# A quantized attention on one core: raw projections in a new order, shifted fp32 queries, and copies and dummy matmuls moved

## What was changed

- The raw projections run as q, k of half 0, values of half 0, then stack, q, k and values of half 1. The small copy of the first stack goes from VectorE to ScalarE; VectorE reduces a half of q or k in one instruction instead of two.
- The queries stay fp32 in `qr`: ScalarE scales them and adds a shift, and TensorE reads their low 16 bits as fp16 (the integer plus 1536). A second matmul per block, with `minus_tile` of -1536 in place of the queries, subtracts the offset. So the scores have 192 matmuls instead of 96, and VectorE's bf16 copy is gone.
- GpSimd scales and shifts the normalised input and the values, for which ScalarE had three passes; ScalarE takes the shift off with a bias where it lays the values out (now before the scores are scaled, not after the exponentials) and where it copies the transposed input.
- The units and floors of the scales are computed on GpSimd instead of VectorE.
- `hold_clock` is called in eight new places, and with other counts in two.
- In the last feed-forward the copy of the second half's stack comes after the fourth gelu instead of the fifth.

```diff
@@ task_list
-    t += raw("aT", 0) + raw("aq", 0) + raw("ak", 0) + raw("aT", 1) + [("av", 0), ("av", 1)]
-    t += raw("aq", 1) + raw("ak", 1) + [("av", 2), ("av", 3)] + red("xn") + red("qkv")
+    t += raw("aT", 0) + raw("aq", 0) + raw("ak", 0) + [("av", 0), ("av", 1)]
+    t += raw("aT", 1) + raw("aq", 1) + raw("ak", 1) + [("av", 2), ("av", 3)] + red("xn") + red("qkv")
@@ GpSimd
+            pool.wait_ge(s["scale_ready"], 1)
+            link(pool.tensor_scalar(sca[:, 4:7], sca[:, 36:39], sca[:, 0:1], None, ALU.mult))
+            pool.tensor_scalar(sca[:, 14:15], sca[:, 4:5], sca[:, 5:6], DH ** -0.5, ALU.mult, ALU.mult)
+            link(pool.tensor_scalar(sca[:, 17:18], sca[:, 9:10], sca[:, 10:11], sca[:, 2:3], ALU.mult, ALU.mult))
+            pool.tensor_scalar(sca[:, 33:34], sca[:, 17:18], TINY * DH ** 0.5, sca[:, 2:3], ALU.mult,
+                               ALU.mult).then_inc(s["units_ready"], 1)
+            pool.wait_ge(s["ki_ready"], 2)
+            pool.wait_ge(s["xscale_ready"], 1)
+            pool.tensor_scalar(xn[:, :, :], xn[:, :, :], sca[:, 12:13], SHIFT, ALU.mult, ALU.add).then_inc(s["xi_ready"], 1)
+            pool.tensor_scalar(vr[:, :, :], vr[:, :, :], sca[:, 11:12], SHIFT, ALU.mult, ALU.add).then_inc(s["v16_ready"], 1)
             pool.wait_ge(s["scale_ready"], 2)
@@ ScalarE
             normalised_stack(0)
...
+            bank = full(act, "aT", 0, 1)
+            act.activation(xt[:, 0, half(0)], bank[:, 0:HALF // 2].bitcast(F16), ACT.Copy).then_inc(s["aT1_ready"], 1)
+            second_input(2)
+            raw_features("aq", qr, 0)
+            second_input(3)
+            raw_features("ak", kr, 0)
+            raw_values(0)
+            normalised_stack(1)
+            raw_values(1)
+            raw_features("aq", qr, 1)
+            raw_features("ak", kr, 1)
+            raw_values(2)
+            raw_values(3)
             table(ACT.Exp)
 
             act.wait_ge(s["scale_ready"], 1)
             for h in range(HALVES):
-                act.activation(q16[:, :, half(h)], qr[:, :, half(h)], ACT.Identity,
-                               scale=sca[0:CH, 9:10]).then_inc(s["q16_ready"], 1)
+                act.activation(qr[:, :, half(h)], qr[:, :, half(h)], ACT.Identity, bias=magic[0:CH, :],
+                               scale=sca[0:CH, 9:10]).then_inc(s["q32_ready"], 1)
             for i in range(HEADS):
                 bank = full(act, "as", i // PAIRS, i % PAIRS)
                 act.activation(S[:, i, :], bank[:, :], ACT.Copy).then_inc(s["s_raw"], 1)
 
-            act.wait_ge(s["xscale_ready"], 1)
-            act.activation(xi16, xn[:, :, :], ACT.Identity, scale=sca[:, 12:13]).then_inc(s["xi16_ready"], 1)
-            act.wait_ge(s["xi16_ready"], 1)
-            act.activation(xi, xi16, ACT.Copy).then_inc(s["xi_ready"], 1)
-            act.activation(v16, vr[:, :, :], ACT.Identity, scale=sca[:, 11:12]).then_inc(s["v16_ready"], 1)
+            act.wait_ge(s["vdi_zero"], 1)
+            act.wait_ge(s["v16_ready"], 1)
+            src = vr[:, :, :].rearrange("p t (g j d) -> p t g j d", g=PAIRS, j=2)
+            dst = vdi.rearrange("p (t b) g (j d) -> p t b g j d", b=2, j=2)
+            for b in range(2):
+                for j in range(2):
+                    p, q = slice(64 * b, 64 * b + 64), slice(64 * j, 64 * j + 64)
+                    act.activation(dst[q, :, b, :, j, :], src[p, :, :, j, :], ACT.Identity,
+                                   bias=unshift[p, 0:1]).then_inc(s["vi_ready"], 1)
...
-                     between=lambda m: stacked("cT", 1) if (h, m) == (0, 4) else None)
+                     between=lambda m: stacked("cT", 1) if (h, m) == (0, 3) else None)
@@ VectorE
+            def largest(col, p, src):
+                return mark(dve.tensor_reduce(amc[p, col:col + 1], src, AX.XY, ALU.max, apply_absolute_value=True))
+
+            def feature_maxima(h, j, buf):
+                dve.wait_ge(s["araw_ready"], 6 * h + 2 * j + 2)
+                largest(24 + 4 * j + h, slice(0, CH), buf[:, :, half(h)])
...
-            raw_maxima(0, lambda: stacked_low(1))
-
+            feature_maxima(0, 0, qr)
+            feature_maxima(0, 1, kr)
+            bank = full(dve, "aT", 1, 1)
+            dve.tensor_copy(xt[:, 0, half(1)], bank[:, 0:HALF // 2].bitcast(F16)).then_inc(s["aT1_ready"], 1)
+            value_maxima(0)
             need(normal_maxima(60, 2, 2))
             dve.tensor_reduce(amc[:, 5:6], amc[:, 58:61], AX.X, ALU.max).then_inc(s["xn_part"], 1)
-            need(raw_maxima(1))
+            value_maxima(1)
+            feature_maxima(1, 0, qr)
+            feature_maxima(1, 1, kr)
+            value_maxima(2)
+            need(value_maxima(3))
...
             for h in range(HALVES):
                 link(dve.tensor_scalar(k16[:, :, half(h)], kr[:, :, half(h)], sca[0:CH, 10:11], None, ALU.mult))
                 for j in range(2):
-                    dve.tensor_scalar(ki[:, :, j, half(h)], k16[:, :, half(h)], const_sb[0:CH, 128 + j:129 + j], None,
-                                      ALU.mult)
-                dve.wait_ge(s["q16_ready"], h + 1)
-                dve.tensor_copy(qi[:, :, half(h)], q16[:, :, half(h)]).then_inc(s["qi_ready"], 1)
-
-            link(dve.tensor_scalar(sca[:, 4:7], sca[:, 36:39], sca[:, 0:1], None, ALU.mult))
-            link(dve.tensor_scalar(sca[:, 14:15], sca[:, 4:5], sca[:, 5:6], DH ** -0.5, ALU.mult, ALU.mult))
-            floor_of(14, 17, 33)
+                    ins = dve.tensor_scalar(ki[:, :, j, half(h)], k16[:, :, half(h)], const_sb[0:CH, 128 + j:129 + j],
+                                            None, ALU.mult)
+                ins.then_inc(s["ki_ready"], 1)
@@ TensorE
-            def scores(stage, h, q, k, pairs=range(PAIRS)):
+            def scores(stage, h, q, k, pairs=range(PAIRS), offset=None):
...
-                            ins = pe.matmul(bank[WIN * b:WIN * b + WIN, 128 * i:128 * i + 128],
-                                            q[p, c, t0:t0 + WIN], k[p, c, :, t0:t0 + WIN], start=True, stop=True)
+                            area = bank[WIN * b:WIN * b + WIN, 128 * i:128 * i + 128]
+                            ins = pe.matmul(area, q[p, c, t0:t0 + WIN], k[p, c, :, t0:t0 + WIN], start=True,
+                                            stop=offset is None)
+                            if offset is not None:
+                                ins = pe.matmul(area, offset[p, :], k[p, c, :, t0:t0 + WIN], start=False, stop=True)
...
             normalised_stack(0)
+            hold_clock(5)
             raw_qk(0)
+            raw_v(0)
             normalised_stack(1)
-            raw_v(0)
+            hold_clock(3)
             raw_qk(1)
             raw_v(1)
             spread("xn")
+            hold_clock(3)
             spread("qkv")
+            hold_clock(8)
             for h in range(HALVES):
-                pe.wait_ge(s["qi_ready"], h + 1)
-                scores("as", h, qi, ki)
+                pe.wait_ge(s["q32_ready"], h + 1)
+                pe.wait_ge(s["ki_ready"], h + 1)
+                scores("as", h, qs, ki, offset=minus_tile)
+            hold_clock(14)
             spread("scores")
+            hold_clock(4)
...
                 end(ins)
+            hold_clock(8)
             spread("prob")
+            hold_clock(5)
...
-            hold_clock(9)
+            hold_clock(15)
 
             pe.wait_ge(s["fcw_ready"], 2)
             pe.wait_ge(s["xs3_ready"], 6)
             stack("cT", 0, xs_b)
-            hold_clock(6)
+            hold_clock(2)
```

More of the change, by code:

```diff
@@ L199, in build_tower @@
         magic = sb("magic", [128, 1])
+        unshift = sb("unshift", [128, 2])
+        minus_tile = sb("minus_tile", [128, WIN], F16)
         table_in = sb("table_in", [128, 1])
@@ L244, in build_tower @@
         vr = x2
-        km16 = km.bitcast(BF16).rearrange("p c j t -> p (c j t)")
         xs_a = split_tokens(km_all[:].bitcast(F16).rearrange("p c j t -> p (c j t)"))
-        qi = km16[:, 0:2 * T].rearrange("p (c t) -> p c t", c=CHUNKS)
-        ki = km16[:, 2 * T:6 * T].rearrange("p (c j t) -> p c j t", c=CHUNKS, j=2)
+        km16f = km.bitcast(F16).rearrange("p c j t -> p (c j t)")
+        qs = qr[:].bitcast(F16).rearrange("p c (t two) -> p c t two", two=2)[:, :, :, 0]
+        ki = km16f[:, 2 * T:6 * T].rearrange("p (c j t) -> p c j t", c=CHUNKS, j=2)
         vdi = ff1_hl[:].bitcast(BF16).rearrange("p z c n -> p (z c n)").rearrange("p (b g d) -> p b g d", g=PAIRS, d=2 * DH)
@@ L251, in build_tower @@
         int16s = hh[:].bitcast(I16).rearrange("p z m t -> p (z m t)")[:, HEADS * 512:]
-        q16 = int16s[0:CH, 0:2 * T].rearrange("p (c t) -> p c t", c=CHUNKS)
         k16 = int16s[0:CH, 2 * T:4 * T].rearrange("p (c t) -> p c t", c=CHUNKS)
-        v16 = int16s[:, 4 * T:4 * T + TILES * D].rearrange("p (t n) -> p t n", n=D)
         y16 = k16
-        xi16 = int16s[:, 0:TILES * D].rearrange("p (t n) -> p t n", n=D)
```

(65 more changed lines are left out.)

## The computation

```python
def fake_quant(x, bits=8):
    qmax = float(2 ** (bits - 1) - 1)
    scale = jnp.maximum(jnp.max(jnp.abs(x)), 1e-08) / qmax
    return jnp.clip(jnp.round(x / scale), -qmax, qmax) * scale

qkv = jnp.einsum('bsd,ed->bse', x, fake_quant(w_in))        # x: layer norm of h
q, k, v = (fake_quant(to_heads(t)) for t in jnp.split(qkv, 3, axis=-1))
scores = fake_quant(jnp.einsum('bhqd,bhkd->bhqk', q, k) / jnp.sqrt(jnp.float32(Dh)))
attn = fake_quant(jax.nn.softmax(scores, -1))
ctx = fake_quant(jnp.einsum('bhqk,bhkd->bhqd', attn, v))
y = jnp.einsum('bsd,ed->bse', ctx, fake_quant(w_out))
r = fake_quant(y) + fake_quant(x)
rn = (r - mean) / jnp.sqrt(var + 1e-5)                      # over all tokens
h = h + fake_quant(rn)
h = h + ffn(layernorm(h))                                   # 192 -> 768 -> 192, gelu
```

## Baseline

| what | value |
|---|---|
| time, median of 3 runs | 256.04 us (255.87 to 259.74) |
| the profiled execution's own time | 256.09 us |
| its span in the profile | 254.2 us |
| PE (TensorE matmul) busy | 202.6 us, 80%, 1737 instructions |
| DVE (VectorE) busy | 202.7 us, 80%, 462 instructions |
| ACT (ScalarE) busy | 141.2 us, 56%, 209 instructions |
| POOL (GpSimd) busy | 44.3 us, 17%, 74 instructions |
| mean granted TensorE clock | 0.913 |

### One profiled run, no edit

How to read it: one execution, slowest core, us unless ns; L and a number is a source line. 1 busy time by engine, 2 the same in 40 slices (tenths; PEclk the granted TensorE clock), 3 DMA queues, 4 the chain that set the end, 5 groups by cost and what they waited for, 6 DMA issues and landing times.

```text
span 254.2 us, 4466 instructions
## 1 busy us (share of the span) xinstructions
PE 202.6 (80%) x1737; PEld 133.1 (52%) x1737; DVE 202.7 (80%) x462; ACT 141.2 (56%) x209; POOL 44.3 (17%) x74
## 2 busy tenths in 40 slices
PE   7899999999999999798988572248397408698985
PEld 3897435447656998553767352112254104353864
DVE  1498999999689794769749999999898787789531
ACT  2015869162266775268533496989994382369420
POOL 6020200140110033020101400037201112262000
PEclk9999999999999999999999996557959855799999
DMA  6996203000000000000000000000000000000002
GB/s 240 415 367 183 93 0 95 0 1 3 0 0 1 3 3 3 3 0 0 3 0 0 5 0 0 3 0 0 1 0 3 0 0 4 0 0 3 31 10 86
DMA packets 4361, 9.88 MB, mean 39 GB/s; under 512 B 569, under 2 KB 2169, under 8 KB 4340
## 3 DMA queue, kind: packets, MB, share of 16 engines
q1 hardware_dynamic: 3908, 9.13, 10.2%
q10 hardware_dynamic: 432, 0.47, 0.6%
HBM read 8.81 MB, written 0.79 MB: 38 GB/s over the span
## 4 chain that ended last, share of the span: by engine, by line
PE 53%; DVE 29%; ACT 6%; issue 5%; POOL 3%; DMA 2%; SPq 0%; DVEq 0%; ACTq 0%; POOLq 0%
PE bank L1487 11%; PE bank L1476 10%; PE bank L1569 6%; PE bank L1466 4%; PE bank L1511 3%; DVE amc L1232 3%; DVE amc L1150 3%; PE bank L1791 2%; PE bank L1425 2%; PE bank L1622 2%; DMA x_sb<-in_x 2%; PE bank L1639 2%; DVE stats L787 2%; POOL pt L451 2%; PE bank L1458 1%
## 5 line engine op out<-in xcount | busy, mean ns | idle before, releaser
L1487 PE MATMUL bank<-xt,ff_hl 128*128 128x512 f16 x120 | 27.5, 379 | 0.8 <-issue 0.5
L510 ACT ACTIVATE pt<-bank,cols_sb,pw 128x512 f32<-128x512 f32 x24 | 18.1, 774 | 9.8 <-PE bank L1487 9.7
L1458 PE MATMUL bank<-const_sb,amc 128*128 128x128 f32 x19 | 5.0, 315 | 21.9 <-DVE amc L1345 9.0
L863 DVE SCALAR_TENSOR_TENSOR hh<-pt,pw,hh 128x512 f16<-128x512 f32 x24 | 17.0, 746 | 3.2 <-ACT hh L500 2.8
L1487 PEld LDWEIGHTS bank<-xt,ff_hl 128*128 128x128 f16 x120 | 11.4, 98 | 14.3 <-ACT xt L486 1.0
L1535 PE MATMUL bank<-wp_sb,x_sb 128*128 128x192 f32 x96 | 16.2, 328 | 1.4 <-DMA x_sb<-in_x 1.4
L1535 PEld LDWEIGHTS bank<-wp_sb,x_sb 128*128 128x128 f32 x96 | 15.5, 190 | 2.1 <-DMA wp_sb<-in_patch_w 1.1
L1569 PE MATMUL bank<-hh,ff_hl 128*96 128x512 f16 x72 | 16.1, 380 | 0.0
L1458 PEld LDWEIGHTS bank<-const_sb,amc 128*128 128x128 f32 x19 | 2.4, 140 | 25.5 <-DVE amc L1345 9.2
L1487 PE MATMUL bank<-xt,fc_hl 128*128 128x512 f16 x60 | 13.8, 379 | 1.3 <-ACT xt L491 1.3
L1476 PE MATMUL bank<-pj_hl,hh 128*128 128x192 f16 x144 | 12.5, 246 | 1.2 <-DVE hh L863 1.2
(11 more groups left out here) (267 smaller groups left out, 507.1 us busy)
## 6 DMA issues: line engine op xcount, KB each, us to landing
x_sb<-in_x SPq DMA_DIRECT2D x7, 384.0 KB, 8.3
wide_in<-in_ff_w SPq DMA_DIRECT2D x1, 768.0 KB, 7.8
wide_in<-in_w_fc SPq DMA_DIRECT2D x1, 768.0 KB, 4.3
out<-xr SPq DMA_DIRECT2D x4, 192.0 KB, 2.0
wp_sb<-in_patch_w SPq DMA_DIRECT2D x2, 288.0 KB, 3.8
wide_out<-in_ff_w SPq DMA_DIRECT2D x1, 576.0 KB, 10.5
win_sb<-in_w_in SPq DMA_DIRECT2D x1, 576.0 KB, 15.1
wide_out<-in_w_proj SPq DMA_DIRECT2D x1, 576.0 KB, 3.5
```

The costliest lines, as they stand in the source:

```text
L510: act.activation(g32[:, n % PAIRS, :], bank[:, :], ACT.Gelu_apprx_tanh, bias=bias[:, m:m + 1], scale=scale).then_inc(s["g_ready"], 1)
L863: dve.scalar_tensor_tensor(out=hh[:, 1, m, half(h)], in0=g32[:, n % PAIRS, :], scalar=up, in1=hh[:, 0, m, half(h)], op0=ALU.mult, op1=ALU. ...
L1458: ins = pe.transpose(bank[:, 128 * (j - a):128 * (j - a) + 128], amc[:, j:j + 1].to_broadcast([128, 128]), eye)
L1487: ins = pe.matmul(bank[:, :], w[:, z, c, 128 * m:128 * m + 128], xt[:, k, half(h)], start=n == 0, stop=n == len(products) - 1)
```

## Forecast, written ahead of the run

VectorE was taken to bound the second attention and TensorE the last feed-forward. Gains of 0.9 + 0.7 + 0.5 + 2.3 + 0.6 = 5.0 us gave about 251.0 us, range 248.0 to 254.0.

## Measured

The kernel now needs 1.0% less time.

The changed kernel took 254.13 us (median of 6 runs, 252.85 to 257.22), the kernel before 257.09 us in the same runs. The ratio is 0.9897, with a 95% interval of 0.9859 to 0.9935: about 2.6 us faster (1.7 to 3.6), half of the 5.0 that were forecast. The medians lie 2.96 us apart; they count executions in a second, slower state, which the ratio leaves out. The profiled executions took 254.4 us (span 252.6) after and 256.09 us (span 254.2) before.

A forecast was written before the change was run, and what follows sets the result against it.

The forecast's parts named there:

- the last feed-forward, forecast at 2.9 us: Behind the batch norm: hidden products about 2.3 us sooner, plus about 0.6 from the second half's earlier input copy.
- two terms in the attention: Second attention: 0.7 us from the projections' maxima and 0.5 us up to the first exponential of the requantized scores.
- That the dummies' clock gain costs nothing elsewhere: Whole changed part, unstated: gains from dummies holding TensorE's clock were summed with no loss in later stretches.
- Scores 0.9 us sooner: Second attention, before score maxima: query copies and units leave VectorE, 1.45 us in all, of which 0.9 counts.
- Projection maxima 0.7: Second attention, raw projections: one fewer stack copy (about 0.4) and half as many feature reductions save 0.7 us.
- Requantized scores 0.5: Second attention: added dummies put TensorE at 2.4 GHz when requantized scores begin, worth 0.5 us up to the first exponential.
- The value layout moved on ScalarE at no cost: Second attention: value layout moves from a slack place into room left by dropped rounding passes, effect nothing.
- Hidden products 2.3 us sooner, and the end with them: Last feed-forward, set by TensorE: fifteen dummies fill its wait and hold the clock; hidden products start about 2.3 us sooner.
- Copy 0.6, dummies 2.3: Last feed-forward: second half's input copy one activation earlier saves about 0.6 us; dummies start hidden products about 2.3 sooner.
- The way to the other side: Clock stays 1.2 GHz under scores, fourteen dummies delay score reduction 3 us, others likewise: 257 us; no separate chance given.

## Review

### Why the prediction was wrong

Forecast were 251.0 us, 5.0 less than before, in a range up to 254.0; measured were 254.13. The direction was right, and the gain, about 2.6 us, was half of the forecast. Of the 3.13 us between forecast and measurement 1.05 is no step of the forecast: the kernel before took 257.09 us beside the changed one, and the forecast had started from 256.04.

The main cause of the measured outcome, 1.0% instead of 2%, is that TensorE's clock fell again further down and gave part of the gain back. The traces show this; that it also holds the median back is argued from them. From the first transposes of the second attention to the end the trace of the changed kernel is 2.57 us shorter. It saves 4.30 us in six stretches and loses 1.73 in two; 1.57 of the loss is the stretch from the context maxima to the output maxima, 7.05 us instead of 5.48. Its first six output products took 2.20 us, most of that at a granted clock of 0.50, against 1.52 us at 1.00 before. The rest of the gap to the 5.0 is mostly the last feed-forward, forecast at 2.9 us and worth 2.17, and two terms in the attention that came 0.28 and 0.43 short.

- **That the dummies' clock gain costs nothing elsewhere: wrong, and the largest miss.** The prediction counted every stretch by itself. In the old kernel's trace the clock fell before the probabilities and was back at about 191.5 us, in time for the output products; in the new one's it stayed up through the probabilities and fell at about 196.5 us, under the output products. With the 13 dummies around the probabilities taken out, and the clock the same until then, the output stage took 5.55 us, and the context stage 12.78 instead of 11.56. In both traces that have the whole changed attention and nothing added the output stage is slow (7.05 and 6.96 us), in all three of the old attention it is 5.48. Why it falls there stays open: in the second of those two, where only the attention was changed, the clock had been at 0.50 from 186 to 189.4 us with the same dummies, and still fell at 196.2. The "TensorE: Matmul & The Clock Gate" page of the Trainium skill (Part 1, "What's actually happening") says that the throttled level is the default and activity releases it. The traces agree in part: the levels are 0.50 and 1.00, with averages between them only where a window holds both, and the clock fell in stretches without matmuls. But it also fell near 159 us, in a microsecond in which TensorE was busy 1.00 of the time.
- **Scores 0.9 us sooner: right.** The stretch to the score maxima shrank from 13.41 to 12.38 us, 1.03, and by 1.02 or 1.03 in every other trace of the changed attention. The doubled matmuls hid behind ScalarE's copies, as said.
- **Projection maxima 0.7: over-sized.** 14.85 to 14.43 us, 0.42. VectorE did begin its maxima 0.66 us sooner (6.07 us behind the normalised stack instead of 6.73), but gave 0.24 back: there it now waits for the second half's raw queries, which come from TensorE through ScalarE (0.26 us of idle time at 150.19).
- **Requantized scores 0.5: the clock's part right, the total nearly nothing.** The clock was up (the window from 165 to 170 us at 0.92 instead of 0.50), and from ScalarE's first scaling to the first exponential it took 1.69 us (168.31 to 170.00) instead of 2.10 (168.52 to 170.62): 0.41 less. But that scaling itself came 0.30 us later behind the score maxima, because fourteen dummies stood ahead of their reduction. So the stretch went from 15.93 to 15.86 us; in the four other traces of this attention it was 15.56 to 16.26.
- **Context stage: not foreseen.** 0.61 us gained, with transposes at full speed and the units moved off VectorE; how it divides between the two is not shown. The prediction had nothing there.
- **The value layout moved on ScalarE at no cost: right.** Its four copies ran from 163.73 to 167.56 us, and ScalarE then still waited 0.75 us for the scale.
- **Hidden products 2.3 us sooner, and the end with them: the first half right, the second over-sized.** They began 2.14 us sooner. But ScalarE works in order and first had to copy the second half's input, which waits for VectorE; the first gelu came 0.44 us sooner, and the copy that leads into the second half 1.73 on top. With only the feed-forward changed these were 0.52 and 1.73: 2.25 us, where 2.9 had been counted. The page named above says that ScalarE's and VectorE's queues are strict first-in first-out ("Architectural detail"); the trace agrees: the first gelu starts at 224.77 us, right behind the input copy of 224.34, although the first hidden products had started at 221.00.
- **Copy 0.6, dummies 2.3: the copy right, the dummies over-sized.** With the old copy and the old dummies, in an execution whose clock happened to stay up, the two stretches took 12.12 and 4.85 us. So the clock is worth 0.48 + 1.05 = 1.53 us when it would have fallen, and nothing when it would not; moving the copy is worth 0.68, the 4.85 us less the 4.17 of a trace with the clock up and the copy moved.
- **The way to the other side: it happened in small.** The fourteen dummies began at a clock of 0.50, which rose at about 165.8 us, and did run past the score maxima, but VectorE had the row maxima to do meanwhile: up to 0.3 us, not 3.

What stays open: how often, and why, the clock falls under the output products. Two traces of two show it, but the timed runs don't tell. The attention's change alone took 254.69 us, ratio 0.9918 (0.9886 to 0.9950), although its trace gained nothing up to the batch norm against the trace of before (74.00 us against 73.78). That trace of before is a quick one: with only the copy of the last feed-forward moved, the same old attention took 75.05 us, its clock at 0.50 for some 3 us under the projections. None of the five traces of the changed attention has that fall, so its gain may be larger than this pair of traces shows. And with 16 more dummies in the gaps before the output products, and a full clock there in the trace, the time was 253.72 us, ratio 0.9890 (0.9847 to 0.9933), no different from the changed kernel. A fix of that stage is thus argued from stretches and not shown in the total.

### What to carry to other kernels

Dummy matmuls that hold the clock through one stage don't rule out a fall in the next; look at which stage it lands in before counting the stage that was helped, and at the same stage in more than one trace, of the old kernel too. When an upstream engine gets faster, follow the in-order program of the engine behind it: the gain is the time until that engine's own earlier work is done. Compare traces by stretches between instructions that both have; here two spans differed by 0.94 us before the changed part began, over a third of the gain.

### What the runs showed of the hardware

- The clock fell while TensorE was busy without a gap: just before 159 us, with the score matmuls of 32 rows by 64 columns in flight and PE busy 1.00 of each microsecond from 158 on. Before that the clock had been up, with TensorE busy 0.15 and 0.69 of the two microseconds from 156 to 158.
- Where the clock falls differs between executions of the same instructions: the old nine and six dummies behind the batch norm took 3.12 and 2.53 us in one trace, 3.70 and 1.47 in another kernel whose code there is the same. Nor does the fall stay in one stage: the old attention lost its clock under the projections in one trace of three.
- GpSimd's two passes over 128x1536 fp32 (1.54 us each) cost VectorE nothing: its seven reductions beside them took 6.91 us, against 6.90 without. GpSimd itself is uneven on tiny work: one operation on three columns took 0.86 us and one on a single column 1.01 in that stage, and one on a single column 0.34 later.

```profile
155.60 0.86 POOL L448 TENSOR_SCALAR sca<-sca 128x3 f32<-128x3 f32 x1 [11.76 <-DVE sca L1226]
...
156.91 1.01 POOL L450 TENSOR_SCALAR sca<-sca 128x1 f32<-128x1 f32 x1
...
195.02 0.34 POOL L469 TENSOR_SCALAR sca<-sca 128x1 f32<-128x1 f32 x1 [7.66 <-DVE sca L1226]
```
